# Cross-attention with scores made a second time, turned, and the division moved behind the value matmuls

## What was changed

The scores come from TensorE twice. First as before, without the probabilities leaving PSUM: only the row minimum (of the negated, scaled scores) and the row sum of the exponential are kept. The minima of four heads are transposed and copied into five additional contraction rows of `q_st` (one of ones, four of shifts); `k_st` holds the mask in one additional row and -1 for its head in four. The second product, with keys on the partitions, is then already masked and shifted; ScalarE takes its exponential straight into `pT`, two heads at a time. The reciprocals of the row sums are transposed once per step, and the output of the value matmuls is multiplied by them.

```diff
-PV_AT = {7: 0, 11: 1, 15: 2, 2: 3}
-AO_AT = 2
-LAG = 2
+PV_AT = {7: 0, 11: 1, 15: 2, 3: 3}
+REC_AT, NORM_AT, AO_AT = 1, 2, 4
...
+def group_before(s, h):
+    return (s, h // GH - 1) if h >= GH else (s.step(-1), G - 1)
...
         @block.sync
+                at_least(sp, pT_made, PAIRS * (y.n - 1) + 2 * (g + 1))
+                row = mask_rows[bass.ds(y.b, 1), :].unsqueeze(1).broadcast_to([1, GH, SK])
+                sp.dma_start(k_st[ONE:ONE + 1, heads, :].bitcast(F32), row).then_inc(k_stacked[g], 16)
...
         @block.scalar
+                    if y.real and h % GH >= 2:
+                        pair = h % GH - 2
+                        act.wait_ge(pT_made, PAIRS * y.n + 2 * g + pair + 1)
...
+                        act.activation(pT[:, g % 2, 2 * pair:2 * pair + 2, :, :].rearrange("p j k t -> p j (k t)"), turned[0:KR, :, 0:KT * T], ACT.Exp, scale=-1.0).then_inc(pT_done, 1)
-                        act.activation(p[:, h % 4, 0:S], p[:, h % 4, 0:S], ACT.Exp, bias=p_min[:, h % 4:h % 4 + 1], scale=-1.0,
-                                       accum_out=p_sum[:, h % 4:h % 4 + 1]).then_inc(exp_done, 1)
+                        act.activation(scores[0:T, h % 2, 0:S], scores[0:T, h % 2, 0:S], ACT.Exp, bias=least[:, h // GH % 2, at:at + 1].bitcast(F32), scale=-1.0,
+                                       accum_out=p_sum[:, s.odd, h:h + 1]).then_inc(exp_done, 1)
+                        act.copy(norm[:, :, :], side[:, 0:G * T].rearrange("p (g t) -> p g t", g=G)).then_inc(norm_done, 1)
-                        act.copy(pT[:, g % 2, :, j, :], turned[0:KR, hh % 2, 0:KT * T].rearrange("p (k t) -> p k t", k=KT)).then_inc(pT_done, 1)
...
         @block.vector
-                        dve.reciprocal(p_rec[:, hh % 4:hh % 4 + 1], p_sum[:, hh % 4:hh % 4 + 1]).then_inc(rec_done, 1)
-                        dve.tensor_tensor_reduce(out=p[:, h % 4, 0:S], in0=scores[0:T, h % 2, 0:S], in1=mask_add[:, s.odd, :],
-                                                 scale=-SCALE, scalar=BIG, op0=ALU.add, op1=ALU.min,
-                                                 accum_out=p_min[:, h % 4:h % 4 + 1]).then_inc(masked, 1)
+                        dve.tensor_reduce(least[:, h // GH % 2, at:at + 1], scores[0:T, h % 2, 0:S], mybir.AxisListType.X, ALU.min).then_inc(least_done, 1)
+                    if y.real and h % GH == 0:
+                        dve.wait_ge(least_made, G * y.n + g + 1)
+                        dve.tensor_copy(q_st[ONE:ROWS, y.odd, :, g, :], turned[ONE:ROWS, 1, 0:T].unsqueeze(1).broadcast_to([ROWS - ONE, GH, T])).then_inc(shift_done, 1)
+                    if z.real and h == REC_AT:
+                        dve.wait_ge(exp_done, H * (z.n + 1))
...
+                        dve.reciprocal(p_rec[:, :, :], p_sum[:, z.odd, :].unsqueeze(2).broadcast_to([T, H, HD])).then_inc(rec_done, 1)
+                        dve.tensor_tensor(ao32[:, :, :], src, norm[:, :, :], ALU.mult).then_inc(ao32_done if z.layer == 0 else ao_scaled, 1)
-                        dve.tensor_scalar(p[:, hh % 4, 0:S], p[:, hh % 4, 0:S], p_rec[:, hh % 4:hh % 4 + 1], None, ALU.mult).then_inc(p_done, 1)
...
         @block.tensor
-                        at_least(pe, masked, H * s.n + h - 1)
-                        pe.matmul(scores[0:T, h % 2, 0:SE], q_st[:, s.odd, h % GH, h // GH, :], k_st[:, h, :], start=True, stop=True).then_inc(s_made, 1)
+                        at_least(pe, exp_done, H * s.n + h - 1)
+                        pe.matmul(scores[0:T, h % 2, 0:SE], q_st[0:ONE + 1, s.odd, h % GH, h // GH, :], k_st[0:ONE + 1, h, 0:SE], start=True, stop=True).then_inc(s_made, 1)
+                    if y.real and h % GH == 0:
+                        pe.wait_ge(least_done, H * y.n + GH * (g + 1))
+                        at_least(pe, pT_done, PAIRS * y.n + 2 * g)
+                        pe.transpose(turned[:, 1, 0:T], least[:, g % 2, :].bitcast(F32), ident[0:T, 0:T]).then_inc(least_made, 1)
+                    if z.real and h == NORM_AT:
+                        pe.wait_ge(rec_done, z.n + 1)
...
+                        for group in range(G):
+                            last = pe.transpose(side[:, group * T:(group + 1) * T], p_rec[:, GH * group:GH * (group + 1), :].rearrange("t j d -> t (j d)"), ident[0:T, 0:T])
-                        pe.wait_ge(p_done, H * y.n + hh + 1)
-                        at_least(pe, pT_done, H * y.n + hh - 1)
-                        for k in range(KT):
-                            last = pe.transpose(turned[0:KR, hh % 2, k * T:(k + 1) * T], p[:, hh % 4, k * KR:(k + 1) * KR], ident[0:T, 0:T])
+                    if y.real and h % GH in (1, 2):
+                        pair = h % GH - 1
+                        pe.wait_ge(shift_done, G * y.n + g + 1)
+                        at_least(pe, pT_done, PAIRS * y.n + 2 * g + pair)
+                        for i in range(2):
+                            j = 2 * pair + i
+                            for k in range(KT):
+                                last = pe.matmul(turned[0:KR, i, k * T:(k + 1) * T], k_st[0:ROWS, GH * g + j, k * KR:(k + 1) * KR], q_st[0:ROWS, y.odd, j, g, :], start=True, stop=True)
                         last.then_inc(pT_made, 1)
```

More of the change, by code:

```diff
@@ L33 @@
 SE = S + S % 2
+SK = SE + 2
+ONE = 96
+ROWS = ONE + 1 + GH
+PAIRS = H // 2
 F = 2048
@@ L72 @@
 FIRST_SCALE_AT = {(NS - 1, 1): (0, 1), (NS - 1, 2): (2, 3)}
-PARTS = 3
+PARTS, K_PARTS = 3, 4
 class Slot:
@@ L184, in attention_layers @@
         kT_hi, kT_lo = sb("kT_hi", [128, G, SE], F32R), sb("kT_lo", [128, G, SE], F32R)
-        q_st = sb("q_st", [96, 2, GH, G, T], F32R)
-        k_st = sb("k_st", [96, H, SE], F32R)
+        q_st = sb("q_st", [128, 2, GH, G, T], F32R)
+        k_st = sb("k_st", [128, H, SK], F32R)
         v32 = sb("v32", [KR, 2, KT, D])
[L188 to L194, removed]
+        mask8, mask_row = sb("mask8", [B, S], U8), sb("mask_row", [B, SK])
+        minus_scale = sb("minus_scale", [T, 1])
+        minus_one, minus_big = sb("minus_one", [B, 1]), sb("minus_big", [B, 1])
+        valid, valid_nan = sb("valid", [B, 1]), sb("valid_nan", [B, 1])
+        mask_rows = nc.dram_tensor("mask_rows", [B, SK], F32, kind="Internal").ap()
+        least = sb("least", [T, 2, 128], F32R)
+        p_sum, p_rec = sb("p_sum", [T, 2, H]), sb("p_rec", [T, H, HD])
+        pT = sb("pT", [KR, 2, GH, KT, T])
+        norm = sb("norm", [128, G, T])
         ao32 = sb("ao32", [128, G, T])
@@ L221, in attention_layers @@
             sem("cT_hi_done"), sem("xT_hi_done"), sem("qT_hi_done"), sem("kT_hi_done"))
-        v_done, exp_done, pT_done, ao_hi_done = (
-            sem("v_done"), sem("exp_done"), sem("pT_done"), sem("ao_hi_done"))
+        v_done, exp_done, pT_done, ao_hi_done, norm_done = (
+            sem("v_done"), sem("exp_done"), sem("pT_done"), sem("ao_hi_done"), sem("norm_done"))
         w_lo_done = sem("w_lo_done")
@@ L232, in attention_layers @@
             sem("cT_done"), sem("xT_done"), sem("q_done"), sem("qT_done"), sem("kT_done"))
-        masked, rec_done, p_done = sem("masked"), sem("rec_done"), sem("p_done")
+        least_done, rec_done, shift_done, ao_scaled = sem("least_done"), sem("rec_done"), sem("shift_done"), sem("ao_scaled")
         ao32_done, ao_done, o_done = sem("ao32_done"), sem("ao_done"), sem("o_done")
-        pads_done, mask_less_one, mask_lowest, mask_ready = (
-            sem("pads_done"), sem("mask_less_one"), sem("mask_lowest"), sem("mask_ready"))
+        pads_done, rows_done, mask_less_one, mask_big, mask_counted, mask_ready, mask_stored = (
+            sem("pads_done"), sem("rows_done"), sem("mask_less_one"), sem("mask_big"), sem("mask_counted"), sem("mask_ready"), sem("mask_stored"))
+        q_bias_ready = sem("q_bias_ready")
         ctx_var, x_var = sem("ctx_var"), sem("x_var")
@@ L244, in attention_layers @@
         s_made, pT_made, pv_made = sem("s_made"), sem("pT_made"), sem("pv_made")
+        least_made, norm_made = sem("least_made"), sem("norm_made")
         block = ctx.enter_context(nc.Block())
@@ L266, in stack_k @@
             def stack_k(y, g):
+                at_least(sp, pT_made, PAIRS * (y.n - 1) + 2 * (g + 1))
+                heads = slice(GH * g, GH * (g + 1))
+                row = mask_rows[bass.ds(y.b, 1), :].unsqueeze(1).broadcast_to([1, GH, SK])
+                sp.dma_start(k_st[ONE:ONE + 1, heads, :].bitcast(F32), row).then_inc(k_stacked[g], 16)
                 at_least(sp, kT_done, G * y.n + g + 1)
                 for part, src in enumerate((kT_hi, kT_hi, kT_lo)):
-                    dst = k_st[HD * part:HD * (part + 1), GH * g:GH * (g + 1), :]
+                    dst = k_st[HD * part:HD * (part + 1), heads, 0:SE]
                     sp.dma_start(dst.bitcast(F32), src[:, g, :].bitcast(F32)).then_inc(k_stacked[g], 16)
@@ L288, in body @@
                     weights(1, "k")
-                if n.real:
-                    at_least(sp, mask_ready, n.n)
                 if m.real:
@@ L293, in body @@
```

(147 more changed lines are left out.)

## The computation

```python
# layer 0 (layer 1: LayerNorm on the hidden side, biases, mask value finfo.min)
a = layer_norm(ctx, gamma, beta)
Q = heads(x @ Wq.T); K = heads(a @ Wk.T); V = heads(a @ Wv.T)
scores = einsum('bhtd,bhsd->bhts', Q, K) * HEAD_DIM ** -0.5
scores = where(mask, scores, -inf)
attn = softmax(scores, axis=-1)
out = einsum('bhts,bhsd->bhtd', attn, V)
x = x + tanh(gate) * (merge(out) @ Wo.T)
...
# after layer 1
y = layer_norm(hidden, ln2_w, ln2_b)
out = hidden + gelu(y @ fc_w + fc_b) @ proj_w + proj_b
```

## Where the time went without the edit

| | before |
|---|---|
| time, median of 3 | 1506.97 us (1505.94 to 1510.51) |
| span of the profiled execution (its own time is not listed apart from the three) | 1512.3 us |
| PE busy | 1440.7 us, 95% |
| PEld (weight loads) busy | 1252.7 us, 83% |
| VectorE (DVE) busy | 906.7 us, 60% |
| ScalarE (ACT) busy | 880.9 us, 58% |
| GpSimd (POOL) busy | 248.3 us, 16% |
| granted TensorE clock, 400 to 1240 us | 0.97 |

### One profiled run, no edit

The page is one execution under the profiler, slowest core; times in us unless marked ns, Lnnn a source line. Parts: engine busy times, 40 slices in busy tenths (PEclk is TensorE's granted clock), DMA queues, the critical chain, the costliest instruction groups (busy, mean ns, idle before and its releaser), DMA issues. The chain is left out here.

```text
span 1512.3 us, 33051 instructions
## 1 busy us (share of the span) xinstructions
PE 1440.7 (95%) x10880; PEld 1252.7 (83%) x10880; DVE 906.7 (60%) x2844; ACT 880.9 (58%) x2219; POOL 248.3 (16%) x291
## 2 busy tenths in 40 slices
PE   5799999999999998999999999999979799999998
PEld 4688888888888887888888888888868599999998
DVE  4576777777777767676666666666647543222312
ACT  4576777767767666666666666666646454232322
POOL 2122222222222221122121111111111101010100
PEclk9899999999999998999999999999989699999999
DMA  7677777777677787677777767777775370202010
GB/s 191 115 125 119 114 124 122 122 122 118 112 122 124 129 164 148 120 117 128 121 119 120 114 112 120 119 119 118 119 151 81 66 195 21 66 1 65 0 44 23
DMA packets 110623, 163.78 MB, mean 108 GB/s; under 512 B 14510, under 2 KB 75950, under 8 KB 110558
## 3 DMA queue, kind: packets, MB, share of 16 engines
q1 hardware_dynamic: 110558, 162.93, 61.1%
HBM read 62.23 MB, written 9.83 MB: 48 GB/s over the span
## 5 line engine op out<-in xcount | busy, mean ns | idle before, releaser
L411 ACT ACTIVATE p<-p,p_min 100x361 f32<-100x361 f32 x512 | 306.6, 599 | 265.4 <-DVE p_min L509 263.1
L729 PE MATMUL turned<-ident,p 100*121 100x100 f32 x1536 | 255.0, 275 | 20.2 <-DVE p L567 20.1
L509 DVE CUSTOM_DVE_ANT_0 p<-scores,mask_add 100x361 f32<-100x361 f32 x512 | 264.8, 517 | 8.3 <-PE scores L672 8.3
L729 PEld LDWEIGHTS turned<-ident,p 100*121 100x121 f32 x1536 | 220.7, 188 | 55.4 <-DVE p L567 29.9
L506 DVE RECIPROCAL p_rec<-p_sum 100x1 f32<-100x1 f32 x512 | 82.2, 161 | 280.9 <-PE scores L672 269.6
L463 ACT COPY pT<-turned 121x300 f32<-121x300 f32 x512 | 209.3, 409 | 64.5 <-PE turned L729 63.5
L567 DVE TENSOR_SCALAR p<-p,p_rec 100x361 f32<-100x361 f32 x512 | 245.4, 479 | 0.0
L672 PE MATMUL scores<-k_st,q_st 96*100 96x362 f32 x512 | 201.7, 394 | 15.5 <-DMA k_st<-kT_lo 8.2
L613 PE MATMUL work<-turned_hi,wk_hi 128*128 128x362 f32 x512 | 171.6, 335 | 2.7 <-DVE wk_lo L486 2.7
L613 PE MATMUL work<-turned_lo,wk_hi 128*128 128x362 f32 x512 | 171.2, 334 | 0.0
L613 PE MATMUL work<-turned_hi,wk_lo 128*128 128x362 f32 x512 | 170.2, 332 | 0.0
(11 more groups left out here) (161 smaller groups left out, 2940.2 us busy)
## 6 DMA issues: line engine op xcount, KB each, us to landing
k_st<-kT_hi SPq DMA_DIRECT2D x256, 181.0 KB, 5.8
ctx_in<-in_ctx SPq DMA_DIRECT2D x32, 726.0 KB
k_st<-kT_lo SPq DMA_DIRECT2D x128, 181.0 KB, 6.9
q_st<-qT_hi SPq DMA_DIRECT2D x64, 200.0 KB, 5.4
q_st<-qT_lo SPq DMA_DIRECT2D x32, 200.0 KB, 5.4
hidden<-x_out SPq DMA_DIRECT2D x32, 200.0 KB
stage<-in_fc_w SPq DMA_DIRECT2D x8, 512.0 KB, 7.4
x_in<-in_x SPq DMA_DIRECT2D x16, 200.0 KB
```

Source lines behind the costliest of these rows:

```text
L411: act.activation(p[:, h % 4, 0:S], p[:, h % 4, 0:S], ACT.Exp, bias=p_min[:, h % 4:h % 4 + 1], scale=-1.0, accum_out=p_sum[:, h % 4:h % 4 + ...
L509: dve.tensor_tensor_reduce(out=p[:, h % 4, 0:S], in0=scores[0:T, h % 2, 0:S], in1=mask_add[:, s.odd, :], scale=-SCALE, scalar=BIG, op0=ALU ...
L729: last = pe.transpose(turned[0:KR, hh % 2, k * T:(k + 1) * T], p[:, hh % 4, k * KR:(k + 1) * KR], ident[0:T, 0:T])
```

## On the chip

The edit cost 11.1% of the run time.

The changed kernel takes 1678.16 us (median of 4, 1672.85 to 1683.18); the kernel before 1508.74 us beside it (1505.94 to 1510.99). The ratio is 1.1112, 95% interval 1.1085 to 1.114: 169 us slower.

A forecast was written before the change was run, and what follows sets the result against it. The prediction took TensorE to set the pace in the attention slots (PE busy 95%) and summed 1507 + 13 + 22 - 55 = 1487 us, 8 times in 10 between 1435 and 1590.

The forecast's parts named there:

- clock to be won back: In attention, slots around waits for scaled probabilities also lose weight-load time and clock, estimated at as much again as about 30 us.
- The new waits ... have a slot or more of slack: Minima before the turned scores, and scores banks held until the exponential ends, have a slot or more of slack.
- Savings of 55 us: TensorE no longer held by the probabilities chain: about 30 us of waits over all attention, as much again around them.
- The turned matmuls, +13 us: Six turned scores matmuls per pair of heads, 0.62 us against 0.48 for transposes; net +0.05 us over 256 pairs.
- the transposes, +22 us: Four new transposes of minima and four of reciprocals per step, 0.7 us x 32 steps on TensorE.
- the weight loads: Loads of 121 columns, about 103 ns each, set the pace of the six turned matmuls: 0.62 us per pair.
- The way to the other side: Float32r matmuls with 100 moving columns cost twice 80 ns: 87 us more, near 1575 us; slower by over 0.3%: 0.40.

## Looking back

### Why the prediction was wrong

The prediction said 1487 us, by 20 us faster; the change made the kernel 169 us slower. The main cause of the outcome is the wide reciprocal: VectorE now takes it over 100x512 elements once per step, in 3.34 us, and TensorE stands still for 2.0 us per step before it can transpose the result. With the reciprocal taken over the 16 row sums (0.24 us) and spread by a copy (0.43 us), and nothing else changed, the kernel took 1569.8 us: 108 of the 169 us gone.

- **The clock.** Those 108 us are more than the stop. The stop is 64 us in the trace (32 times 2.0). Behind most of the stops, 25 of the 32, the granted clock falls from 2.4 to 1.2 GHz for some 3 us or twice that, so that matmuls of 512 columns come every 0.42 us instead of 0.23; by the mean clock (0.955 against 0.978) that is 151 against 69 us at half clock, worth (151 - 69) / 2 = 41 us. With TensorE given 2.4 us of matmuls to do in place of standing still, the kernel took 1648.1 us, 30 us less than with the stop, and the mean clock was 0.978. The prediction had no term for a fall of the clock, though it counted on clock to be won back.
- **"The new waits ... have a slot or more of slack": this is the step that failed.** It looked at the minima and at the scores banks and left out the reciprocals, the new chain whose end TensorE meets within the same slot or the next: there was no slack, and TensorE waited 2.0 us for it in every one of the 32 steps. The kernel before had reciprocals of 100x1 at 161 ns, which is nearly all fixed cost and says nothing of 512 columns; between 16 and 512 columns the runs show (3344 - 244) / 496 = 6.25 ns per column. The Trainium skill, in "VectorE: DVE Perf Modes", section "First, the fixed hardware budget", says that VectorE makes a reciprocal by an iterated divide with a repeat count of 8; the trace agrees in kind, in that 512 columns take 3.34 us against 0.43 for a copy of the same size, though no run shows the repeat count.
- **Savings of 55 us: far too large.** They were taken from 20 us of waits for scaled probabilities in a part of the kernel, spread over all attention (30) and then nearly doubled. The whole trace before has no more than those 20 us, and none of them ahead of 560 us. In eleven steady steps of layer 0 PE was busy in all of 384.77 us, at clock 1.00: there was nothing to save. With the narrow reciprocal the same eleven steps take 410.76 us, 12.3 of them waiting: value matmuls for ScalarE's exponentials, projections for GpSimd's low parts of the context, transposes for VectorE. VectorE's lighter load (279 to 231 us busy in that stretch) bought no time there, as it was not what TensorE waited for. In layer 1 the waits were there and did go: eleven steps had 8.9 us of standing still before and 4.3 with the narrow reciprocal, but took 401.62 us instead of 393.24, as PE was busy for 12.9 us more.
- **The turned matmuls, +13 us, and the transposes, +22 us: right in their sum, by luck.** Six turned matmuls take 0.58 us against the 0.62 forecast; per step, added up from the starts in the timelines of layer 0, the turned matmuls of the kernel with the narrow reciprocal take 4.85 us where the transposes took 4.26, 19 us over 32 steps. The new transposes take 0.29 and 0.2 us per step, 16 us. So one is 6 us over its forecast and the other 6 under. The scores matmuls give back up to 0.2 us per step, and the projections take 0.25 to 0.5 more, for a cause that was not tried.
- **What sets the pace of the turned matmuls.** The prediction named the weight loads. That fits, but was not tried by itself: in the trace with the narrow reciprocal the second of six starts 52 ns after the first (median), and every one behind it, the next product too, 105 to 106 ns after the one before, which is also the distance of their loads. The transposes of the reciprocals, with the same 100 moving columns but 128 columns of weights, come 85 ns apart, and their loads take 0.14 us each instead of 0.18. The Trainium skill, in "TensorE: Matmul & The Clock Gate", section "LDWEIGHTS (loading the stationary operand)", gives a load as columns / 1.2 ns, 101 ns for 121 columns and 107 for 128. The trace agrees within 5 ns at 121 columns and not at 128, where the shorter distance that was measured counts.
- **The way to the other side was the wrong one.** As the strongest way to a slower kernel the prediction feared that a float32r matmul with 100 moving columns takes 160 ns. It took 97.

So the sum with sizes measured is 1509 + 64 (stop) + 41 (clock) + about 62 that stay with the narrow reciprocal = 1676 us. Without any division the kernel took 1559.6 us, so some 52 us of those 62 come from making the scores twice, with the minima and the longer start. By the traces they lie mostly in layer 0 (34.98 us a step before, 37.2 without the division), less in layer 1, some in the start; which of the new waits costs how much by itself was not tried.

VectorE's occupancy can do harm by itself too. It is no further term of the sum, as no such wait shows in the changed kernel's trace. But with the narrow reciprocal, and the wide one run in addition behind the work that TensorE waits for, the kernel took 1615.1 us, 45 us more: the minimum behind the reciprocal held the exponential, that held ScalarE's copy of the transposed reciprocals, and that held the next transposes into the bank.

### What to carry to other kernels

When small per-head instructions are gathered into one per step, price the new one at its own size and look at who waits for it and what stands behind it in its engine's queue: here 512 reciprocals of 161 ns became 32 of 3.34 us that TensorE waited for. Broadcast after a reciprocal, not before it. On a tightly packed TensorE a stop of 2 us can cost well over its length, because the granted clock may fall behind it (here 41 us beside 64 us of stops); and before counting saved waits, look whether the stretch has any (a window with PE busy for its full length has none).

### What the runs showed of the hardware

- A stop of TensorE of 2.0 us, once per step, was followed in 25 of 32 steps by a fall of the granted clock to 0.50, 0 to 1.9 us after work had begun again, so the price came after the stop and mostly in other matmuls than the ones that waited. Stops of 1.15 us per step, in the kernel with the wide reciprocal run in addition, left the mean clock at 0.977, that of the kernel without them (0.978). Matmuls put in place of the stop, 2.44 us per step, kept the mean clock at 0.978.
- Float32r matmuls with 121 columns of weights and only 100 moving columns, six in a row, took 97 ns each on average at the full clock; the float32 transposes that they replace, with nearly the same shapes but three in a row, 80 ns. In both groups the weight loads start about 105 ns apart. Transposes with 100 moving columns and 128 columns of weights came 85 ns apart: a load of 128 columns took 0.14 us, one of 121 columns 0.18.
- VectorE's reciprocal costs 6.25 ns per float32 column between 16 and 512 columns (0.24 and 3.34 us); a copy of 512 columns takes 0.43 us.
